# Row-wise n, a whole-row band matrix, and xn transposed by DMA from the sixth tile on

## What was changed

The rounded n is stored row by row in DRAM, and a window is loaded by one transposing DMA in place of four plain ones. The cast of xn to bf16 goes from ScalarE to GpSimd, into the second half of nTw, which the second window now takes only after the tiles. From tile index 5 on xn is transposed from SBUF to SBUF by a DMA from the sync queue into one of three buffers; TensorE still transposes the first five. The band matrix is stored and loaded in whole rows. The bias rows go from SBUF to SBUF and no longer through DRAM. All 64 "qu" units are done in the first phase; four of them were in the second before. The order of the first steps is changed to match.

```diff
-TW = 142
+TW = 143
+DX_FROM = 5
+def qu_step(p):
+    return 5 if p in (21, 25, 29, 31) else 4
-    scr_n = ap("scr_n", [NT + 1, 128, D], BF16, "Internal")
+    scr_n = ap("scr_n", [(NT + 1) * 128, D], BF16, "Internal")
-    scr_T = ap("scr_T", [NH, 143 * 128], BF16, "Internal")
+    scr_T = ap("scr_T", [128 * NH * TW], BF16, "Internal")
...
     def sp_n(e, p):
-        e.wait_ge(v_nT, p + 1)
-        e.dma_start(out=scr_n[p + 1], in_=nT[:, (p % 2) * D:(p % 2 + 1) * D]).then_inc(d_n[p % 2], 16)
+        e.wait_ge(v_n, p + 1)
+        e.dma_start(out=scr_n[128 * (p + 1):128 * (p + 2), :],
+                    in_=nbf[:, (p % 3) * D:(p % 3 + 1) * D]).then_inc(d_n[p % 3], 16)
...
     def sp_win(e, w):
...
-        for i in range(2):
-            e.dma_start(out=nw[:, :, 8 + 128 * i:136 + 128 * i], in_=xv(scr_n[2 * w + 1 + i])).then_inc(d_nw[w % 2], 16)
-        e.dma_start(out=nw[:, :, 0:8], in_=xv(scr_n[2 * w])[:, :, 120:128]).then_inc(d_nw[w % 2], 16)
-        e.dma_start(out=nw[:, :, 264:272], in_=xv(scr_n[2 * w + 3])[:, :, 0:8]).then_inc(d_nw[w % 2], 16)
+        r0 = 128 + WIN * w - 8
+        e.dma_start_transpose(out=nw, in_=scr_n[r0:r0 + FW, :]).then_inc(d_nw[w % 2], 16)
+
+    def sp_xT(e, p):
+        e.wait_ge(p_xb, p + 1)
+        e.wait_ge(t_w[1], p - 2)
+        e.dma_start_transpose(out=xnT_of(p).rearrange("p (k c) -> p k c", k=KC), in_=xnb_of(p)).then_inc(d_xT[p % 3], 16)
...
-        e.dma_start(out=scr_T.rearrange("h (t c) -> t h c", c=143),
-                    in_=Zs.rearrange("p (h c) -> p h c", h=NH)).then_inc(d_t1, 16)
+        e.dma_start(out=scr_T.rearrange("(t c) -> t c", t=128), in_=Zs).then_inc(d_t1, 16)
...
-        e.dma_start(out=Tz[:].rearrange("p (h c) -> p h c", h=NH),
-                    in_=scr_T[:, 0:TW * 128].rearrange("h (t c) -> t h c", c=TW)).then_inc(d_t2, 16)
+        e.dma_start(out=Tz[:, 0:NH * TW - 1],
+                    in_=scr_T[0:128 * (NH * TW - 1)].rearrange("(t c) -> t c", t=128)).then_inc(d_t2, 16)
...
+            if p + 2 < NT:
+                sp_xT(e, p + 2)
...
+    def pool_xb(e, p):
+        e.wait_ge(v_xn, p + 1)
+        if p - 2 >= DX_FROM:
+            e.wait_ge(d_xT[(p - 2) % 3], 16 * dx_count(p - 2))
+        elif p >= 2:
+            e.wait_ge(t_x, p - 1)
+        e.tensor_copy(xnb_of(p), xn[:]).then_inc(p_xb, 1)
...
         for p in range(3, NT):
-            pool_rstd(e, p)
+            if p + 3 < NT:
+                pool_rstd(e, p + 3)
+            if p + 2 < NT:
+                pool_xb(e, p + 2)
...
-    def pe_tn(e, p):
...
-            if nx:
+            if p + 1 < DX_FROM:
                 pe_tx(e, p + 1)
...
-            if nx:
-                pe_tn(e, p + 1)
...
     def ln_c(e, p):
...
-        e.wait_ge(a_xb, p + 1)
+        e.wait_ge(p_xb, p + 1)
...
-    def dve_nT(e, p):
...
-            if k in LEFT_AT:
-                dve_clip(e, "qu", LEFT[LEFT_AT.index(k)])
```

More of the change, by code:

```diff
@@ L107, in bg_units @@
     if QU_FROM <= p < NT:
-        i = QU_STEP * (p - QU_FROM)
-        return [("qu", u) for u in range(i, i + QU_STEP)]
+        i = sum(qu_step(t) for t in range(QU_FROM, p))
+        return [("qu", u) for u in range(i, i + qu_step(p))]
     return []
+def qu_step(p):
+    return 5 if p in (21, 25, 29, 31) else 4
 def mu_step(p):
     return {4: 4, 15: 5}.get(p, 5 + p % 2)
-QU_STEP = 4
-LEFT = list(range(QU_STEP * (NT - QU_FROM), NU))
-LEFT_AT = [7 + 4 * i for i in range(len(LEFT))]
 def build_nc():
@@ L136, in build_nc @@
     out_h = ap("out", [CORE_T, D], F32, "ExternalOutput")
-    scr_n = ap("scr_n", [NT + 1, 128, D], BF16, "Internal")
+    scr_n = ap("scr_n", [(NT + 1) * 128, D], BF16, "Internal")
     scr_r = ap("scr_r", [CORE_T, D], F32, "Internal")
-    scr_T = ap("scr_T", [NH, 143 * 128], BF16, "Internal")
-    scr_b = ap("scr_b", [3, E2], BF16, "Internal")
+    scr_T = ap("scr_T", [128 * NH * TW], BF16, "Internal")
     ctx = ExitStack()
@@ L166, in build_nc @@
     xn = sa("xn", [128, D])
[L167 to L170, removed]
+    xnT = sa("xnT", [128, 3 * D], BF16)
+    nbf = sa("nbf", [128, 3 * D], BF16)
     sg = sa("sg", [128, 2 * 512])
@@ L219, in build_nc @@
     zrow = stgb[:, 4 * D:5 * D]
-    xT2 = convT[:, 0:D]
     f1bank = [bk[0], bk[1], bk[2], bk[3]]
@@ L226, in build_nc @@
     d_b1 = sem("d_b1_in")
-    d_bs = sem("d_b1_parts_stored")
     d_br = sem("d_bias_rows")
@@ L236, in build_nc @@
     d_r = [sem("d_r0"), sem("d_r1")]
-    d_n = [sem("d_n0"), sem("d_n1")]
+    d_n = [sem("d_n0"), sem("d_n1"), sem("d_n2")]
     d_bg = [sem(f"d_stage{i}") for i in range(8 + 12)]
@@ L250, in build_nc @@
     a_w1 = sem("a_W1_cast")
-    a_xb = sem("a_xn_bf16")
+    p_xb = sem("p_xn_bf16")
     a_xT = sem("a_xnT")
@@ L273, in build_nc @@
     v_n = sem("v_n_bf16")
-    v_nT = sem("v_nT")
     v_gl = [sem("v_glu0"), sem("v_glu1")]
@@ L288, in build_nc @@
     t_x = sem("t_xnT")
-    t_n = sem("t_nT")
+    d_xT = [sem(f"d_xnT{i}") for i in range(3)]
     t_w = [sem("t_W1_set0"), sem("t_W1_set1")]
@@ L307, in xnT_of, with xnb_of, dx_count @@
     def xnT_of(p):
-        return xT2 if p == 2 else xnT[:, (p % 2) * D:(p % 2 + 1) * D]
+        return xnT[:, (p % 3) * D:(p % 3 + 1) * D]
+    def xnb_of(p):
+        return nTw[:, KC * FW + (p % 2) * D:KC * FW + (p % 2 + 1) * D]
+    def dx_count(p):
+        return (p - DX_FROM) // 3 + 1
     def w1_banks(p, s):
@@ L380, in sp @@
         e.wait_ge(p_set, 4)
-        e.dma_start(out=scr_n[0], in_=zrow).then_inc(d_z, 16)
+        e.dma_start(out=scr_n[120:128, :], in_=zrow[0:8, :]).then_inc(d_z, 16)
         e.wait_ge(v_f, 1)
-        e.dma_start(out=scr_T.rearrange("h (t c) -> t h c", c=143),
-                    in_=Zs.rearrange("p (h c) -> p h c", h=NH)).then_inc(d_t1, 16)
+        e.dma_start(out=scr_T.rearrange("(t c) -> t c", t=128), in_=Zs).then_inc(d_t1, 16)
         sp_x(e, 4)
@@ L406, in sp @@
                 sp_n(e, p + 1)
+            if p + 2 < NT:
+                sp_xT(e, p + 2)
             if is_w2(p):
                 sp_r(e, p - 4)
-            if p in (24, 28):
+            if p == 24:
                 e.wait_ge(d_z, 16)
[L411 to L415, removed]
+                e.wait_ge(d_n[0], 16 * 2)
+                e.wait_ge(d_n[1], 16 * 2)
+                e.wait_ge(d_n[2], 16 * 2)
+                sp_win(e, 0)
+        for i in range(3):
+            e.wait_ge(d_n[i], 16 * 11)
+        for p in range(NT - 3, NT):
+            e.wait_ge(d_xT[p % 3], 16 * dx_count(p))
+        sp_win(e, 1)
         sp_r(e, 29)
@@ L471, in pool @@
         pool_rstd(e, 0)
-        e.wait_ge(v_bp, 1)
-        e.dma_start(out=scr_b.rearrange("i (p c) -> p i c", p=128),
-                    in_=b1p.rearrange("p (i c) -> p i c", i=3)).then_inc(d_bs, 16)
         pool_rstd(e, 1)
[L476 to L479, removed]
+        pool_xb(e, 0)
         pool_rstd(e, 2)
-        for kc in range(0, KC, 2):
-            pool_w1(e, kc)
+        pool_xb(e, 1)
+        pool_w1(e, 0)
+        pool_xb(e, 2)
+        pool_w1(e, 2)
+        pool_w1(e, 4)
+        pool_rstd(e, 3)
+        pool_w1(e, 6)
         e.dma_start(out=b2b[:], in_=b2b_h[:]).then_inc(d_cw, 16)
@@ L485, in pool @@
         e.dma_start(out=cbc[:], in_=cb_h[:]).then_inc(d_cw, 16)
+        pool_xb(e, 3)
+        pool_rstd(e, 4)
+        pool_xb(e, 4)
+        pool_rstd(e, 5)
         for p in range(3, NT):
-            pool_rstd(e, p)
-            if p in (5, 6):
-                for kc in range(4 * (p - 5), 4 * (p - 4)):
+            if p + 3 < NT:
+                pool_rstd(e, p + 3)
+            if p + 2 < NT:
+                pool_xb(e, p + 2)
+            if p in (3, 4):
+                for kc in range(4 * (p - 3), 4 * (p - 2)):
                     pool_w2(e, kc)
@@ L510, in pe_tx @@
     def pe_tx(e, p):
-        e.wait_ge(a_xb, p + 1)
[L512 to L515, removed]
+        e.wait_ge(p_xb, p + 1)
+        if p:
+            e.wait_ge(a_xT, p)
         for kc in range(KC):
-            i = e.transpose(bT[:, kc * 128:(kc + 1) * 128], xnb[:, kc * 128:(kc + 1) * 128], idb[:])
+            i = e.transpose(bT[:, kc * 128:(kc + 1) * 128], xnb_of(p)[:, kc * 128:(kc + 1) * 128], idb[:])
         i.then_inc(t_x, 1)
-    def pe_tn(e, p):
[L521 to L527, removed]
     def w1_cast_wait(e, s, kc):
@@ L540, in pe_w1 @@
             if kc == 0:
-                e.wait_ge(a_xT, p + 1)
+                if p < DX_FROM:
+                    e.wait_ge(a_xT, p + 1)
+                else:
+                    e.wait_ge(d_xT[p % 3], 16 * dx_count(p))
                 if p >= 3:
@@ L562, in pe_bias_half @@
         if p == 0 and s == 0:
-            e.wait_ge(d_br, 48)
+            e.wait_ge(d_br, 192)
             e.wait_ge(p_set, 1)
@@ L620, in pe_f1 @@
         if hc == 0:
-            e.wait_ge(d_nw[w % 2], 64 * (w // 2 + 1))
+            e.wait_ge(d_nw[w % 2], 16 * (w // 2 + 1))
         if k == 0:
@@ L656, in pe @@
         pe_tx(e, 0)
+        pe_w1(e, 0, 0, range(0, 5))
         pe_tx(e, 1)
-        pe_w1(e, 0, 0, range(0, KC))
```

(80 more changed lines are left out.)

## The computation

```python
xn = _layernorm(x, axis=-1)                       # rows of 1024
x = x + attn(xn) + ffn(xn)

# attn: gated linear unit, depthwise convolution over 15 rows, linear layer
h = einsum('btd,de->bte', xn, W1) + b1
a, g = jnp.split(h, 2, axis=-1)
y = a * sigmoid(g)
conv = conv_general_dilated(y, filt, ..., feature_group_count=D)   # softmax filter, 16 heads
return einsum('btd,de->bte', conv, W2) + b2

# ffn: ternary weights, 8-bit activations
h = bit_linear(xn, w1)                            # xn is rounded row by row: that is n
h = silu(depthwise_conv1d(h, conv_w, conv_b))     # 3 taps over the rows
return bit_linear(h, w2)
```

## Baseline

| | us |
|---|---|
| time, median of 3 runs (1449.5 to 1451.69) | 1450.32 |
| profiled execution, its own time | 1458.0 |
| its span, slowest core (cores: 1441.5 to 1456.4) | 1456.4 |
| TensorE busy | 1364.0 (94%) |
| VectorE / ScalarE / GpSimd busy | 1075.5 / 863.8 / 462.8 |
| transpose group of xn for tile 5 in the chain | at 91.1 |
| last transpose of n | at 467.7 |
| store of the band matrix (572 KB), to landing | 29.0 |
| load of the band matrix (568 KB), to landing | 9.9 |
| ScalarE copy of xnT, each / VectorE copy of nT, each (median) | 1.024 / 0.681 |

### Profiler output for the unedited kernel

How to read it: one execution, slowest core, us unless ns; L and a number is a source line. 1 busy time by engine, 2 the same in 40 slices (tenths; PEclk the granted TensorE clock), 3 DMA queues, 4 the chain that set the end, 5 groups by cost and what they waited for, 6 DMA issues and landing times.

```text
span 1456.4 us, 29889 instructions; the slowest of 8 cores (1441.5 to 1456.4 us)
## 1 busy us (share of the span) xinstructions
PE 1364.0 (94%) x9447; PEld 818.9 (56%) x9447; DVE 1075.5 (74%) x2025; ACT 863.8 (59%) x1248; POOL 462.8 (32%) x517
## 2 busy tenths in 40 slices
PE   3689999999999967999999999999999999999998
PEld 1244444444444545666666666666666666666653
DVE  5365565778786577788778887887788787878873
ACT  3246776489888785555555555555555555555540
POOL 5242122212210003243243333432433433425335
PEclk9789999999999999999999999999999999999999
DMA  9987998336865520132321421322223213312223
GB/s 273 198 294 264 307 310 299 134 109 190 293 235 156 177 62 16 44 65 71 72 60 47 100 61 45 74 80 53 61 57 89 60 44 86 77 45 60 73 59 87
DMA packets 121466, 177.94 MB, mean 122 GB/s; under 512 B 76452, under 2 KB 76624, under 8 KB 121312
## 3 DMA queue, kind: packets, MB, share of 16 engines
q1 hardware_dynamic: 98576, 97.13, 22.6%
q10 hardware_dynamic: 17792, 61.51, 13.2%
q0 software_dynamic: 4944, 17.39, 7.3%
HBM read 132.94 MB, written 43.07 MB: 121 GB/s over the span
## 4 chain that ended last, share of the span: by engine, by line
PE 67%; DVE 11%; issue 9%; ACT 6%; DMA 4%; ACTq 1%; SPq 1%; DVEq 1%; POOL 0%; POOLq 0%
PE bk L630 26%; PE bk L648 13%; PE bk L650 8%; PE bT L650 6%; PE bk L553 3%; PE bk L555 3%; PE bk L613 3%; PE bk L614 3%; DMA scr_T<-stg 2%; DMA xr<-xin 2%; DVE mx L1133 2%; ACT tapA L830 1%; DVE lnc L1022 1%; DVE y L1118 1%; PE bC L595 1%
## 5 line engine op out<-in xcount | busy, mean ns | idle before, releaser
L630 PE MATMUL bk<-nTw,q 128*128 128x258 bf16 x4096 | 509.0, 274 | 29.1 <-DVE y L1118 29.0
L830 ACT ACTIVATE tapA<-bk,cb_c,cw_c 128x256 f32<-128x256 f32 x512 | 287.1, 562 | 372.3 <-PE bk L630 372.3
L630 PEld LDWEIGHTS bk<-nTw,q 128*128 128x128 fp8e4 x4096 | 396.1, 98 | 145.0 <-issue 41.5
L648 PE MATMUL bk<-q,n2T 128*128 128x512 fp8e4 x1024 | 387.4, 378 | 1.7 <-DVE n2T L1167 1.7
L1111 DVE SCALAR_TENSOR_TENSOR tapA<-bk,cw_c,tapA 128x256 f32<-128x256 f32 x512 | 241.7, 480 | 174.6 <-ACT tapA L830 172.3
L503 POOL TENSOR_TENSOR qt<-h2a,s2b 128x1024 f32<-128x1024 f32 x64 | 158.2, 2477 | 393.6 <-ACT s2b L948 212.0
L503 POOL TENSOR_TENSOR qt<-h2b,s2b 128x1024 f32<-128x1024 f32 x64 | 158.3, 2484 | 263.8 <-DVE n2T L1167 162.5
L1118 DVE SCALAR_TENSOR_TENSOR y<-bk,cw_c,tapA 128x256 f32<-128x256 f32 x512 | 222.1, 474 | 0.3
L553 PE MATMUL bk<-W1s,xnT 128*128 128x512 bf16 x512 | 200.9, 392 | 0.0
L555 PE MATMUL bk<-W1s,xnT 128*128 128x512 bf16 x512 | 200.0, 391 | 0.0
L650 PE MATMUL bT<-q,n2T 128*128 128x512 fp8e4 x512 | 193.9, 379 | 0.0
(11 more groups left out here) (115 smaller groups left out, 1502.5 us busy)
## 6 DMA issues: line engine op xcount, KB each, us to landing
stg<-fw2t ACTq DMA_DIRECT2D x40, 512.0 KB, 6.2
xr<-xin SPq DMA_DIRECT2D x33, 512.0 KB, 8.7
scr_r<-rt SPq DMA_DIRECT2D x32, 512.0 KB, 3.7
ro<-scr_r SPq DMA_DIRECT2D x32, 512.0 KB, 3.7
ro<-xin POOLq DMA_DIRECT2D x32, 512.0 KB, 5.4
out<-ro SPq DMA_DIRECT2D x32, 512.0 KB, 2.7
q<-fw1t ACTq DMA_DIRECT2D x31, 512.0 KB, 8.8
q<-fw2t ACTq DMA_DIRECT2D x24, 512.0 KB, 8.4
```

The costliest lines, as they stand in the source:

```text
L630: i = e.matmul(bank[:, 0:258], q1[:, kc * HID + hc * 128:kc * HID + (hc + 1) * 128], nTw[:, o:o + 258], start=(kc == 0), stop=(kc == KC - 1))
L648: e.matmul(b0[:, 0:512], lhs, q2[:, hc * D:hc * D + 512], start=(hc == 0), stop=(hc == HC - 1))
L830: e.activation(tapA[:, (k % 4) * WIN:(k % 4 + 1) * WIN], bank[:, 1:1 + WIN], Act.Identity, bias=cbc[:, hc:hc + 1], scale=cwc[:, hc * 3 + 1 ...
```

## On the chip

Change in run time: +4.2%.

The changed kernel takes 1511.38 us (median of 4 runs, 1506.23 to 1515.96) against 1450.07 us; the ratio is 1.0424, with a 95% interval of 1.0404 to 1.0444. It is 4.2% slower.

A forecast was written before the change was run, and what follows sets the result against it. TensorE was taken to bound the stretch where the change acts (busy 78.85 of 80 us from 160 to 240 us). The sum was 1450 - 31 - 15 - 3 + 4 = 1405 us, with 1386 to 1428 in eight cases of ten.

The forecast's parts named there:

- 31 us of transposes taken off TensorE: Steady tiles: 29 groups of n and 28 of xn leave TensorE, 57 x 0.54 = 31 us gained.
- 15 us at the start: Kernel start: band matrix store in whole rows saves 21 us, of which 15 us are counted.
- 3 us at the second phase's start: Second phase's start: the four weight units taken out of it save 3 us.
- 4 us given back: Tiles: busy DMA engines get transposes on top, and ScalarE and VectorE are close behind TensorE; 4 us lost.
- the strongest rival: Tiles: transposing DMA is slow or queues behind the weights, giving 1489 us; chance of slower 0.12.
- is issued more than a tile ahead: Tiles: reason given against the rival; the transposed tile's early issue, where a tile takes about 13 us.
- 28 waits of 3 us, 84 us: Rival's size in the tiles: TensorE waits 3 us for each late transpose, 28 tiles cost 84 us.
- 57 groups of 0.54 us, all on the path: Steady tiles: each removed group of eight transposes shortens the time by 0.54 us, 31 us in all.
- I had put 8: Kernel start: the band matrix's store, 29.03 us before, was put at about 8 us with whole rows.
- loaded well ahead: Second phase: its windows are loaded well ahead and it keeps its TensorE work; no time was counted for this.

## Review

### Why the prediction was wrong

The prediction was 1405 us (1386 to 1428), from 31 us of transposes taken off TensorE, 15 us at the start, 3 us at the second phase's start, and 4 us given back. The kernel took 1511.38 us.

- **The main cause.** From the sixth tile on, xn is transposed by a DMA that lands too late, and TensorE waits for it: 70.5 us on the slowest core. Back on TensorE, with all else of the change kept, the kernel took 1.0023 times the time before (1456.2 us). The transpose is late because its 1024 small packets go one for one with the 4 KB packets of the weight stream on ScalarE's queue (1136 and 1140 packets in 16 us, 0.44 and 4.15 MB). With the weights in 2 KB pieces and the same bytes the kernel took 1479.67 us; in a kernel that leaves out three quarters of the weight bytes, transposes landed after 5.5 us in place of 19.0 us, the wait was gone and the time was 1441.56 us. That last run also frees bandwidth, so it shows contention with the weights as a whole; that the size of the pieces has a part of its own is shown by the run in 2 KB pieces.
- **The step that failed** was the sentence that set the strongest rival aside. The rival was that the transposing DMA is slow or queues behind the weights; the sentence said that the transposed tile "is issued more than a tile ahead", and the sum took 4 us for full DMA engines and close rivals of TensorE together. For every second tile from 7 to 15 it is not: the transpose of tile 13 was issued at 209.04 us, as the product of tile 12 began (209.3 us), because it stands on the sync queue behind a store that waits for VectorE. That is one step ahead, in which TensorE has about 15 us of work (15.1 us from tile 16 to 17, where it had no wait). The transpose landed 21.98 us after its issue: 6.1 us until its first packet, behind the load of x and the store of n, and 15 us among the weight packets. A late landing then delays the gate, VectorE's attention rows, their store, and so the issue of the next transpose. Issued first in each step, the kernel took 1493.12 us: the lateness moved to the load of x behind it (22.9 us). The rival had the mechanism. That its size was near is in part luck: 28 waits of 3 us, 84 us, were written down, and 9 waits of up to 26.8 us, 70.5 us, were measured. The DMA share of 0.93 and a load of x of 15.26 us stood in the profile before. The landing times of that stretch would not have shown the danger: from 100 to 270 us the loads of x landed after 8.3 us there and the stores of n after 8.1 us (medians). The number of packets comes nearer: 64 small packets for each engine, each behind a weight packet of about 0.18 us, are 12 us on top of what stands ahead on the queue (an estimate from the 8825 packets and the share of 58.9% of the weight queue in that stretch).
- **"57 groups of 0.54 us, all on the path"** held for the price and not for the path. TensorE's 78.85 us of 80 from 160 to 240 us were read as the bound for all tiles. From tile 17 to 21, where the weight queue was nearly idle, the changed kernel took 49.8 us against 53.4 to 54.1 us before, close to the 4.3 us of eight groups. With 29 groups of n gone and xn transposed by TensorE, tiles 5 to 13 took 99.3 to 102.8 us against 103.8 to 109.9 us, so the gain came there. But from 160 to 240 us that kernel had TensorE at 74.7 to 76.8 of 80 us, the DMA engines at 0.99 to 1.00, and the weight loads in the chain: two limits lay close together. Tiles 13 to 17 then took 53.7 to 56.7 us against 51.7 to 53.8 us, and tiles 21 to 31 took 137.7 to 138.7 us against 134.9 us. So the gain was given back.
- **The start was right at first and given back later.** The band matrix's store fell from 29.03 to 14.23 us (I had put 8), and tile 4 began 14.5 us earlier, where 15 were forecast. The match is luck: the store saved 14.8 us and not 21. By tile 5 only 6.6 us were left: the product with W2 waited 6.2 us for GpSimd's cast of W2, and the load of x took 24.03 us. I took the gain at the first tile for the gain at the end.
- **The second phase's start** was to gain 3 us with four weight units moved ahead. From tile 32 to the end the kernel took 5.1 us longer on the slowest core, and every kernel with the change took 984.1 us or more, against 981.9 to 983.2 us. The sum also had no term for what the units cost where they went. In the steps 21, 25 and 29, which took a fifth unit, a pair of tiles took 28.2 to 29.3 us with xn transposed by TensorE, and 26.8 to 27.2 us before. The units were not moved back by themselves, so that they are the cause is likely and not shown.
- **The first window** was to be loaded well ahead. Its transposing load held the sync queue for 20.44 us amid the tiles, and TensorE then waited 26.8 us. With that load issued after the tiles, this wait vanished, but the time fell only from 1511.38 to 1505.38 us, so it is no main cause.

### What to carry to other kernels

A DMA that brings work off the busiest engine joins every queue that shares the DMA engines. Before moving a transpose there, look up the DMA share of that very stretch, and count packets, not bytes: 64 small packets per engine beside a stream of 4 KB packets took about as long as 64 of those (15 us here, and 1.5 us without the stream). Landing times of transfers in large pieces say little about it (8 us in the same stretch before). Then compare that time with the work that lies between the issue and the use, step by step and not on average: here a step had 10 or 15 us. A DMA share over 0.9 beside an engine that is 99% busy means two bounds close together: relieving one of them bought 1.1 us for each pair of tiles until the other one held. Work that is moved out of one phase needs a term for the phase that takes it. What is behind such a DMA on its own queue (loads, stores) is late too: reordering that queue took a third of the loss away and moved the rest.

### What the runs showed of the hardware that was not expected

- One transposing DMA of 128x1024 bf16 landed after 3.1 us with no weights under way and after 32.5 us at worst, a factor of ten, with the same bytes. The worst one stood behind the load of a window on its queue; beside the weights alone the longest was 24.1 us (tile 15).
- Two queues shared the DMA engines by packets: 1136 to 1140 with weights in 4 KB pieces, 1182 to 1178 in 2 KB pieces, while the bytes stood at 0.44 to 4.15 MB and 0.55 to 2.14 MB.
- Issuing a transposing DMA can hold the issuing queue itself: 20.44 us for one of 272x1024 while the engines were full, and 4.08 us for the next one, after the tiles.
- TensorE's waits cost a second time: from 160 to 240 us the granted clock was 0.87 to 0.91 where it had been 0.94 to 1.00, and it was 0.50 in the 20 us without work, behind which products started 0.43 us apart in place of 0.22 us.
